# Decoder block on one core: first layer norm on pairs of batches, bias additions moved into self attention, and the query staging of cross attention issued from another queue

## The edit

- First stage: the statistics wait for each quarter of `x` by itself and no longer for the constants; the rows are normalised without a loop straight into `RES`; TensorE turns them in pairs of batches; ScalarE copies a pair at a time straight into `hsT_all`, without a loop.
- The additions of `bo` and `ln_b` move into GpSimd's self attention, one batch at a time, behind `mix_store`. The five small gate operations on VectorE move behind `take_v` of the first batch; GpSimd still waits for them before its first work of self attention.
- Variances for the second norm are formed in two portions between the VectorE loops of self attention (now three loops), the rest in the first cross batch; `EARLY` is 11, not 12.
- Last self batch: TensorE turns and projects the first queries one step earlier, ScalarE copies them ahead of `exps(b, 3)`.
- Start of cross attention on GpSimd: queries of batch 0 and keys and queries of batch 1 are split ahead of the two `root_res` calls that close self attention.
- All cross batches: SP, not ScalarE, writes the split queries to DRAM, ahead of the reads of the keys; the load of the next context moves behind the reads of the queries.

```diff
             for g in range(4):
                 sp.dma_start(X[:, 4 * g:4 * g + 4, :],
-                             t["x"][4 * g:4 * g + 4].rearrange("b s d -> s b d")).then_inc(x_in, 16)
+                             t["x"][4 * g:4 * g + 4].rearrange("b s d -> s b d")).then_inc(x_in[g], 16)
...
                     sp.dma_start(k_spread[b.u, :, c * P:c * P + P, :].rearrange("t p k -> p t k"), kparts[:, :, c, :]
                                  ).then_inc(k_out[c], 16)
-                if not first:
+                sp.wait_ge(q_split, b.n + 1)
+                for c in range(DC):
+                    sp.dma_start(q_spread[:, c * P:c * P + P, :].rearrange("t p s -> p t s"), qparts[:, :, c, :]
+                                 ).then_inc(q_out[c], 16)
+                if not first:
+                    if not isinstance(b.n, int):
+                        sp.compute_val((b.n + 1) * 16)
+                        sp.compute_val((b.n - 1) * H)
+                    sp.wait_ge(fill_set, 1)
                     sp.wait_ge(x2_done, (b.n - 1) * H)
-                if not last:
-                    load_context(b.next())
                 for c in range(DC):
                     sp.wait_ge(k_out[c], (b.n + 1) * 16)
...
+                if not last:
+                    load_context(b.next())
                 for k, (_, kp) in enumerate(TERMS):
                     sp.dma_start(kst[b.u][k * HD:(k + 1) * HD, H // 2:],
...
             pool.wait_ge(c_in, 5 * 16)
-            with pool.Fori(0, B // 2) as i:
-                for u in range(2):
-                    b = i * 2 + u
-                    pool.wait_ge(hs_ready[u], i + 1)
-                    pool.tensor_tensor(RES[:, at(b), :], hs[u][:].unsqueeze(1), bo_row[:].unsqueeze(1),
-                                       ALU.add).then_inc(hs_kept[u], 1)
-            with pool.Fori(0, B // 2) as i:
-                for u in range(2):
-                    b = i * 2 + u
-                    pool.tensor_tensor(X[:, at(b), :], X[:, at(b), :], lnb_row[:].unsqueeze(1),
-                                       ALU.add).then_inc(x_lnb, 1)
+            for u in range(2):
+                pool.wait_ge(hs_ready[u], B // 2)
+                pool.wait_ge(hs_turned[u], B // 4)
             pool.wait_ge(trig, 6)
+
+            def add_biases(b):
+                pool.tensor_tensor(RES[:, at(b.n), :], RES[:, at(b.n), :], bo_row[:].unsqueeze(1), ALU.add).then_inc(hs_kept, 1)
+                pool.tensor_tensor(X[:, at(b.n), :], X[:, at(b.n), :], lnb_row[:].unsqueeze(1), ALU.add).then_inc(x_lnb, 1)
...
                     mix_store(u, i)
+                    add_biases(Batch(i, u))
                     root_res(Batch(i - 1, u))
...
             split_keys(Batch(0, 0), True)
+            split_queries(Batch(0, 0))
             root_res(Batch(B // 2 - 1, 0))
-            split_queries(Batch(0, 0))
             add_xbo(Batch(0, 0))
+            split_keys(Batch(0, 1), False)
+            split_queries(Batch(0, 1))
             root_res(Batch(B // 2 - 1, 1))
-            split_batch(Batch(0, 1))
-            pool.wait_ge(s_ve, 3)
+            add_xbo(Batch(0, 1))
+            pool.wait_ge(s_ve, 4)
             pool.tensor_tensor(rstd[:, EARLY:B], ve[:, EARLY:B], neghalf[:, EARLY:B], ALU.pow).then_inc(s_rstd, 1)
...
-            with act.Fori(0, B // 2) as i:
-                for u in range(2):
-                    act.wait_ge(hs_turned[u], i + 1)
-                    act.wait_ge(lg_done[u], i)
-                    act.copy(hsT[u][:], bank[u][:, 0:DC * S].rearrange("p (c s) -> p c s", c=DC)).then_inc(hsT_ready[u], 1)
-                    act.wait_ge(hsT_ready[u], i + 1)
-                    act.copy(hsT_all[:, :, bass.ds((i * 2 + u) * S, S)], hsT[u][:]).then_inc(hsT_kept[u], 1)
+            for m in range(B // 2):
+                u = m % 2
+                act.wait_ge(hs_turned[u], m // 2 + 1)
+                act.copy(hsT_all[:, :, 2 * m * S:(2 * m + 2) * S], bank[u][:, 0:2 * DC * S].rearrange("p (c s) -> p c s", c=DC)
+                         ).then_inc(hsT_ready[u], 1)
...
-                        if n == 7:
-                            spread_queries(b.next())
...
-            turn_rows(w_ap, 2 * H)
+            first_turn(0)
+            for m in range(1, B // 2):
+                first_turn(m)
+                first_products(m - 1)
+            first_products(B // 2 - 1)
...
+            if last:
+                pe.wait_ge(xk_ready[0], DC)
+                turn_xrows(x0, None)
             turn_probs(b, 1)
             if not last:
                 proj_v(b.next())
             else:
-                pe.wait_ge(xk_ready[0], DC)
-                turn_xrows(x0, None)
+                proj_xq(x0)
...
+            for g in range(4):
+                dve.wait_ge(x_in[g], 16)
+                for b in range(4 * g, 4 * g + 4):
+                    dve.bn_stats(stat[:, b, :], X[:, b, :]).then_inc(s_stat, 1)
+            statistics(0)
+            all_rows()
             dve.wait_ge(c_in, 5 * 16)
-            dve.tensor_copy(ident16[:], ident[0:S, 0:S]).then_inc(consts, 1)
-            dve.wait_ge(x_in, 4 * 16)
-            all_stats(X)
-            statistics(0)
-            rows()
...
-            with dve.Fori(1, B // 2 - 1) as i:
-                self_batch(Batch(i, 1), False, False, True)
-                self_batch(Batch(i + 1, 0), False, False, True)
+            for lo, hi, seen in ((1, 4, 0), (4, 6, EARLIER), (6, 7, EARLY)):
+                if seen:
+                    variances(0 if seen == EARLIER else EARLIER, seen)
+                with dve.Fori(lo, hi) as i:
+                    self_batch(Batch(i, 1), False, False, True)
+                    self_batch(Batch(i + 1, 0), False, False, True)
```

More of the change, by code:

```diff
@@ L46 @@
 V_STEPS = (7, 9, 13)
-EARLY = B - 4
+EARLY = B - 5
+EARLIER = 6
 HALF = FF // 2
@@ L239, in decoder @@
         rows3 = nc.dram_tensor("rows3", (T + P, D), F32, kind="Internal").ap()
-        x_in, c_in, w1_in, w2_in, w3_in = sem("x_in"), sem("c_in"), sem("w1_in"), sem("w2_in"), sem("w3_in")
-        consts = sem("consts")
+        x_in = sems("x_in", 4)
+        c_in, w1_in, w2_in, w3_in = sem("c_in"), sem("w1_in"), sem("w2_in"), sem("w3_in")
+        consts, ident_kept = sem("consts"), sem("ident_kept")
         s_stat, s_mv, s_ve, s_rstd = sem("s_stat"), sem("s_mv"), sem("s_ve"), sem("s_rstd")
         hs_ready, hs_turned, hsT_ready, lg_done = sems("hs_ready"), sems("hs_turned"), sems("hsT_ready"), sems("lg_done")
-        hs_kept, hsT_kept = sems("hs_kept"), sems("hsT_kept")
+        hs_kept = sem("hs_kept")
         x_lnb = sem("x_lnb")
@@ L255, in decoder @@
         mix_step = sem("mix_step")
-        s_done, esc_done, s_read, max_done, exp_done = (sems("s_done"), sems("esc_done"), sems("s_read"),
-                                                        sems("max_done"), sems("exp_done"))
+        s_done, esc_done, s_read, exp_done = sems("s_done"), sems("esc_done"), sems("s_read"), sems("exp_done")
         p_turned, pT_ready, pv_done = sems("p_turned"), sems("pT_ready"), sems("pv_done")
@@ L427, in root @@
             def root(k):
-                pool.wait_ge(s_ve, k + 1)
+                pool.wait_ge(s_ve, k)
                 pool.tensor_tensor(rstd[:], ve[:], neghalf[:], ALU.pow).then_inc(s_rstd, 1)
@@ L438, in _ @@
                 pool.memset(xv[u][:, :, :, HD:], 0.0).then_inc(consts, 1)
-            pool.wait_ge(consts, 9)
+            pool.wait_ge(consts, 8)
             for u in range(2):
@@ L442, in _ @@
                 pool.memset(xv[u][:, :, :, HD:HD + 1], 1.0).then_inc(consts, 1)
-            pool.wait_ge(consts, 13)
-            root(0)
+            pool.wait_ge(consts, 12)
+            root(1)
             pool.wait_ge(c_in, 5 * 16)
-            with pool.Fori(0, B // 2) as i:
-                for u in range(2):
-                    b = i * 2 + u
-                    pool.wait_ge(hs_ready[u], i + 1)
-                    pool.tensor_tensor(RES[:, at(b), :], hs[u][:].unsqueeze(1), bo_row[:].unsqueeze(1),
-                                       ALU.add).then_inc(hs_kept[u], 1)
-            with pool.Fori(0, B // 2) as i:
-                for u in range(2):
-                    b = i * 2 + u
-                    pool.tensor_tensor(X[:, at(b), :], X[:, at(b), :], lnb_row[:].unsqueeze(1),
-                                       ALU.add).then_inc(x_lnb, 1)
+            for u in range(2):
+                pool.wait_ge(hs_ready[u], B // 2)
+                pool.wait_ge(hs_turned[u], B // 4)
             pool.wait_ge(trig, 6)
+            def add_biases(b):
+                pool.tensor_tensor(RES[:, at(b.n), :], RES[:, at(b.n), :], bo_row[:].unsqueeze(1), ALU.add).then_inc(hs_kept, 1)
+                pool.tensor_tensor(X[:, at(b.n), :], X[:, at(b.n), :], lnb_row[:].unsqueeze(1), ALU.add).then_inc(x_lnb, 1)
             def lone_keys(b, first):
@@ L496, in _ @@
                 mix_store(u, 0)
+                add_biases(Batch(0, u))
             with pool.Fori(1, B // 2) as i:
```

(107 more changed lines are left out.)

## What the kernel has to compute

```python
# x (16, 112, 256), ctx (16, 375, 192), 16 heads of 16
def _L0_attn_ref(hs, ...):            # hs = layernorm(x)
    q, k, v, eq, ek = heads of hs @ W.T + b
    attn = softmax(scale * q k^T + 0.5 * scale * decay * eq ek^T)
    amps   = sigmoid(hs @ amp_w.T + amp_b)
    phases = tanh(hs @ ph_w.T + ph_b) * pi
    sup    = v @ mix_w + mix_b
    mixed  = v + 0.3 * amps * cos(phases) * sup + 0.3 * amps * sin(phases) * roll(sup, 1)
    res = hs + (attn @ mixed) @ Wo.T + bo
    return layernorm(res) * ln_g + ln_b
x = x + _L0_attn_ref(layernorm(x), ...)
x = x + _L0_xattn_ref(layernorm(x), ctx, ctx, ...)   # softmax attention over 375 context rows
x = x + _L0_ffn_ref(layernorm(x), ...)               # 8 experts, the best 2 of each row
```

## Baseline

| what | value |
|---|---|
| median of 3 runs | 1050.91 us (1046.75 to 1056.75) |
| the profiled execution's own time | 1060.76 us |
| its span in the profile | 1058.3 us |
| PE busy over the span | 911.5 us (86%) |
| DVE, ACT, POOL busy | 559.6, 418.2, 376.1 us |
| first stage (span start to first self scores) | 0 to 63.6 us |
| self attention, then cross attention | to about 302 us, then to about 700 us |
| granted TensorE clock, 100 to 280 us | 1.00 |
| granted TensorE clock, 325 to 340 and 340 to 370 us | 0.71 and 0.50 |
| granted TensorE clock, 400 to 500 us | 0.97 |

### One profiled run, no edit

One profiled execution on the slowest core, in us unless ns is written; L12 is line 12 of the kernel. 1 busy time (PEld: TensorE's weight loads), 2 busy tenths in 40 slices (PEclk: granted clock), 3 DMA queues, 4 the chain that ended last, 5 costly groups with the idle time before them and its releaser, 6 DMA issues.

```text
span 1058.3 us, 22816 instructions
## 1 busy us (share of the span) xinstructions
PE 911.5 (86%) x6890; PEld 669.2 (63%) x6891; DVE 559.6 (53%) x1776; ACT 418.2 (40%) x980; POOL 376.1 (36%) x548
## 2 busy tenths in 40 slices
PE   0789999999866999998888999863699999999996
PEld 0667777777544666666666666653567667667764
DVE  3348777778726366667767667735422222222221
ACT  1735555455512344455555455521022323323321
POOL 3743434433523222234322234010134444444442
PEclk9979999999966588999999999965599999999998
DMA  9100000000043445445566554349824444444342
GB/s 219 22 1 2 0 1 0 0 0 0 0 97 82 99 88 117 100 96 107 123 122 124 99 96 107 76 150 390 299 70 109 118 119 110 108 127 113 105 128 44
DMA packets 72289, 99.61 MB, mean 94 GB/s; under 512 B 23096, under 2 KB 59464, under 8 KB 72232
## 3 DMA queue, kind: packets, MB, share of 16 engines
q1 hardware_dynamic: 50880, 85.43, 30.5%
q0 software_dynamic: 6720, 9.18, 5.3%
q10 hardware_dynamic: 14656, 4.59, 1.7%
HBM read 78.67 MB, written 20.49 MB: 94 GB/s over the span
## 4 chain that ended last, share of the span: by engine, by line
PE 56%; DVE 11%; issue 10%; POOL 10%; ACT 7%; DMA 2%; ACTq 1%; SPq 1%; DVEq 1%; POOLq 1%
PE banks L1180 11%; PE banks L1199 10%; PE banks L819 4%; PE banks L981 4%; POOL big L511 3%; POOL big L513 3%; PE banks L854 3%; PE banks L971 3%; PE banks L1191 3%; ACT big L628 2%; PE banks L1026 2%; POOL big L515 2%; PE banks L1014 2%; PE banks L994 2%; PE banks L866 2%
## 5 line engine op out<-in xcount | busy, mean ns | idle before, releaser
L1444 DVE TENSOR_REDUCE big<-banks 112x1 f32<-112x375 f32 x256 | 134.8, 542 | 86.7 <-PE banks L994 86.1
L678 ACT ACTIVATE big<-banks 125x336 f32<-125x336 f32 x256 | 110.6, 453 | 86.5 <-PE banks L1014 72.6
L1180 PE MATMUL banks<-big,xT 128*128 x280 | 127.9, 600 | 1.1 <-DVE xT L1635 0.6
L1199 PE MATMUL banks<-big,work 128*128 x560 | 126.8, 379 | 0.8 <-ACT work L777 0.8
L1643 DVE TENSOR_TENSOR work<-banks,work 128x512 f32<-128x512 f32 x70 | 45.3, 686 | 142.3 <-DMA work<-in_b 132.8
L511 POOL TENSOR_TENSOR big<-big 128x375 f32<-128x375 f32 (+1 forms) x48 | 38.7, 805 | 220.5 <-ACT big L706 219.7
L1014 PEld LDWEIGHTS banks<-big,work 108*125 108x125 bf16 x768 | 86.5, 146 | 42.3 <-ACT big L678 27.2
L1199 PEld LDWEIGHTS banks<-big,work 128*128 128x128 f32 x560 | 103.7, 190 | 14.2 <-issue 1.5
L994 PE MATMUL banks<-work,big 96*112 96x375 bf16 x256 | 92.0, 360 | 22.7 <-DVE big L1444 13.0
L772 ACT ACTIVATE work<-work 128x512 f32<-128x512 f32 x70 | 43.0, 630 | 170.0 <-DVE work L1643 170.0
L1014 PE MATMUL banks<-big,work 108*125 108x112 bf16 x768 | 90.3, 229 | 20.4 <-ACT big L678 20.3
(11 more groups left out here) (187 smaller groups left out, 1581.4 us busy)
## 6 DMA issues: line engine op xcount, KB each, us to landing
work<-in_b SPq DMA_DIRECT2D x35, 640.0 KB, 3.7
work<-k_spread SPq DMA_DIRECT2D x192, 93.8 KB, 3.4
big<-in_w SPq DMA_DIRECT2D x16, 1024.0 KB, 13.4
k_spread<-big SPq DMA_DIRECT2D x32, 281.2 KB, 3.2
big<-q_spread SPq DMA_DIRECT2D x96, 56.0 KB, 3.3
big<-in_ctxT SPq DMA_DIRECT2D x16, 281.2 KB, 3.5
q_spread<-big ACTq DMA_DIRECT2D x32, 84.0 KB, 2.7
X<-in_x SPq DMA_DIRECT2D x4, 448.0 KB, 5.6
```

Source lines behind the costliest of these rows:

```text
L678: act.activation(xprobT[n % 8][:], bank[2 + n % 2][0:KBS, 0:KB * S], ACT.Exp, scale=SCALE).then_inc(xexp_done, 1)
L1180: m = pe.matmul(bank[2 + k][:, :], xT[j.u][:, c, :], w1[:, at(e), c, k * HALF:(k + 1) * HALF].rearrange("p e f -> p (e f)"), start=(c == 0 ...
L1199: m = pe.matmul(bank[6 + j.u][:, 0:D], hidT[j.u][:, f, :], w2[:, at(e), f, :].rearrange("p e d -> p (e d)"), start=(f == 0), stop=(f == FC ...
L1444: dve.tensor_reduce(nmax_x[:, n:n + 1], bank[n % 2][0:S, 0:KV], AX.X, ALU.max, negate=True).then_inc(xmax_done, 1)
```

## Forecast, written ahead of the run

The prediction took waits in three places to lie on the path that sets the end: 1051 - 23 - 8 - 3 - 3 - 10 + 2 + 2 = 1008 us, range 990 to 1026 with 8 chances in 10.

## On the chip

The edit saved 3.5% of the run time.

The changed kernel took 1017.9 us in the median (1006.41 to 1028.28, 4 runs) against 1050.38 us before (4 runs); the ratio is 0.9653, with a 95% interval of 0.9604 to 0.9701. Timed again on another occasion it took 1012.4 us (1010.68 to 1027.32) against 1051.15 us, ratio 0.962 (0.9598 to 0.9641). The ratios leave out the changed kernel's slowest execution of each occasion (1028.28 and 1027.32 us), which count as slow, so they are not the quotients of the medians. Both medians lie in the range of the prediction, 4 to 10 us above its middle.

What follows compares the result with a forecast made beforehand.

Steps and rivals of the forecast that it cites:

- First stage, forecast minus 23: Before self attention: statistics run as x lands, so first self scores come near 40 us instead of 63.7, minus 23 us.
- plus 2 in self attention: Self attention: GpSimd takes two more additions a batch; plus 2 us for what VectorE loses.
- the first row would be normalised near 17 us: First stage: with statistics run as x lands, the first row comes at about 17 us instead of 23.2.
- the gate sum would stand near 25: First stage: sixteen rows at 0.42 us on VectorE take about 7 us, so the gate sum comes near 25, not 47.2.
- moving the gate operations would neither add nor save: First stage, behind the gate sum: the projections keep their length and the move neither adds nor saves much.
- the old ring: First stage before: sixteen batches pass VectorE, TensorE and two ScalarE copies, 1.5 us a batch, until the gate sum at 47.2.
- Start of cross attention, forecast minus 11: Start of cross attention: minus 8 us as TensorE's 6.2 us idle goes, with earlier staging; minus 3 from earlier first queries.
- ScalarE waits for queries that GpSimd splits only behind the last `root_res`: Start of cross attention: GpSimd sat 20.8 us before that root, second batch's splits behind it; TensorE idled 6.2 us.
- The clock, forecast minus 3: Around the start of cross attention: the clock, 0.50 from 340 to 370 us, may recover sooner, minus 3 us.
- Later cross batches, forecast minus 8 net: Some 13 later cross batches: gaps of about 1.1 us for ScalarE's query issue go, minus 10 us; 2 may come back.
- The return: Later cross batches: the later context load may give back 2 us of the 10 saved.
- The feared end above 1060 us: SP's transfer order starts each of 15 cross batches 4 us late: 60 us back, about 1066 us; slower given 0.02.

## Looking back

### Why the prediction held, and which of its steps did not

**The main cause.** The kernel went from 1050 us to 1012 to 1018 because TensorE waits less in three places, and for each a run shows what it is worth. The first stage put alone into the kernel before gave 17.6 us (1033.5 against 1051.2). Taking the issue of the split queries off ScalarE (with the context load moved behind the query reads) gave 10.5 us alone in the kernel before (1039.6 against 1050.1) and cost 20.8 us when it alone was undone in the changed kernel (1033.2 against 1012.4), or 15.3 us against the changed kernel's other median of 1017.9. GpSimd's old order at the start of cross attention, put back alone, cost 9.3 us (1021.7 against 1012.4), of which 7.8 us had built up before the second cross batch (cross batch 1 in what follows). One part's worth depends on the others: the changed kernel with only the issue back on ScalarE took 1033.2 us, no better than the first stage alone. Its start of cross attention was 8.4 us shorter than with the first stage alone, but cross batch 1 took 6.6 us more, at a granted clock of 0.51 against 0.74, and the later batches 5.3 us more.

**First stage, forecast minus 23, and plus 2 in self attention; measured minus 17.6 for both.** The step that the first row would be normalised near 17 us was right (16.4). The step that the gate sum would stand near 25, since a row costs 0.42 us on VectorE, was wrong: it started at 35.2. VectorE did write the 16 rows in 5.3 us, but TensorE then took 2.16 us for each of eight pairs, 0.80 for the transposes and 1.36 for eight products with 32 columns, and those stand behind one another on one engine. The kernel before hid this, as its ring was slower than TensorE. The step that moving the gate operations would neither add nor save was wrong the other way: from the start of the gate sum to the first self scores it was 16.5 us before (47.2 to 63.6) and 11.9 after (35.2 to 47.0), 4.6 less; in a second trace of the changed kernel it was 14.5, 2.0 less. Before, the first query projection was taken up only behind the five gate operations. TensorE stood still for 3.54 us in front of the key projection; in the changed kernel the pause was 0.79 us, in every trace. The sixteen matmuls behind it took 3.75 us before and 2.04 us in four of the six traces with the new first stage, but 3.75 us again in the other two. So the shorter pause is what the move gave, and the faster matmuls are the clock, which came with it in some executions only. The timeline of PE, before:

```profile
55.18 3.75 PE L819 MATMUL banks<-big 128*128 128x112 f32 x16 [3.54 <-DVE big L1289]
```

and after:

```profile
39.38 2.04 PE L817 MATMUL banks<-big 128*128 128x112 f32 x16 [0.79 <-DVE big L1270]
```

**Table loads.** Part of the old ring, which the prediction took as two copies a batch, was a table load in every turn of ScalarE's loop but the first. The timeline of ACT, before, has

```profile
26.03 1.28 ACT L611 ACT_TABLE_LOAD   x1
...
28.96 1.28 ACT L611 ACT_TABLE_LOAD   x1
```

eight in all on that line (1.28 us each), one of them ahead of the loop, though nothing but copies runs there. The seven inside the loop, 9.0 us in all, stand on the chain of waits. The unrolled loop after has none between its copies. No run removed the loads and nothing else, so their share of the gain is read from the chain and not measured. The Trainium skill gives about 1283 ns for a load, on its page "ScalarE: Activation LUTs", section "What ACT_TABLE_LOAD costs"; the trace has 1283 ns.

**Start of cross attention, forecast minus 11, measured minus 10.** That ScalarE waits for queries that GpSimd splits only behind the last `root_res` was right. From the first key projection to that of cross batch 1 it was 63.7 us before and 53.9 us in both traces of the changed kernel. Most of it is GpSimd's order: with that put back it was 62.4 us, and with the issue put back on ScalarE 56.5 us. SP's issue alone in the kernel before left it at 64.2 us. The 1.8 us between 62.4 and 64.2 are about what the earlier turn and projection of the first queries in the last self batch brought; no run took that part, or the variances in portions, by itself.

**The clock, forecast minus 3.** This term isn't shown. The same matmuls of cross batch 1 took 21.3 us at a granted clock of 0.91 in both traces of the changed kernel and 31.8 us at 0.53 before, which looks like 10 us. But the trace of before is of its kernel's slowest execution, and the kernel before with only the new first stage took 25.7 us there, at 0.74. What the changed kernel wins in batch 1 it can lose later: one batch of its second trace took 27.0 us at 0.81. Where the clock does show in the times is the issue put back on ScalarE. There cross batch 1 took 32.3 us at 0.51, and the 20.8 us that it cost are more than the 11 us of waits in the later batches and the 2.6 us at the start of cross attention; against executions of the changed kernel with a similar mean clock (1017.9 us) it cost 15.3 us, which those waits nearly fill.

**Later cross batches, forecast minus 8 net, measured some 10.6 in waits.** The cause was right: TensorE waited 14 times for ScalarE, 14.1 us in all, and that is 0.3 us once SP issues the queries. The return was sized at 2 us and measured 4.3 us of waits for the context where this part was put alone into the kernel before, and 3.3 and 3.6 us in the changed one. Loading the context earlier only swapped these for 4.1 us of waits for the queries.

**Self attention, forecast plus 2.** Nothing was lost: from the first self scores to the first key projection it was 218.2 us before, 217.0 us with the new first stage alone and 217.5 us in the changed kernel, where GpSimd was busy for 94.2 us in 190 us of it, against 76.0 in 191 before. The feared end above 1060 us did not come, as the transfers delayed on SP were waited for 4 us in all and not 4 us a batch.

**Why the sum came out.** In the second timing the whole gain was 38.7 us, where 43 were forecast. The new first stage with the additions in self attention gave 17.6 us of the 23 - 2 = 21 forecast for them. That leaves 21.1 us for the rest, where 8 + 3 + 3 + 8 = 22 were forecast. The removed waits make up 20.6 of these 21.1 us: 10 at the start of cross attention and 10.6 in the later batches. Nothing is left over for the clock's 3 us, and the later batches gave about as much more than forecast. That these two cancel is luck. The first median, 1017.9 us, lies 9.9 us above 1008, and the changed kernel's executions differ by more than that (1006.4 to 1028.3 us).

**What stays open.** Why the granted clock stays low for longer at the start of cross attention in some kernels isn't settled. Before and with the issue on ScalarE it stayed near the lower level while PE was busy for 99% of cross batch 1; in the other traces it rose within that batch. Each of these clocks is one execution, and no run changed the clock and nothing else. So it is also open how much of the 31.8 us before belongs to the kernel and how much to that execution. The Trainium skill says on its page "TensorE: Matmul & The Clock Gate", section "What's actually happening", that the half-rate state is the default and that activity releases it. The long pauses before cross batch 1 agree with the fall; the 32.03 busy of 32.31 us at 0.51 do not agree with the release, and the measurement decides.

### What to carry to other kernels

When a loop is unrolled or a ring of engines loosened, work out each engine's own cost of one turn: the second slowest engine sets the new pace, here TensorE with 2.16 us a pair where VectorE needed 0.7. An in-order compute engine should not issue a DMA that waits for a slower engine's result; a queue that computes nothing can hold that wait, and then the order of transfers on it decides which one is waited for. Judge the parts of a change both alone and by taking each out: here one part was worth 10.5 us one way and 20.8 us the other, some 5 us of the latter going with a lower granted clock.

### What the runs showed of the hardware

- A loop of nothing but copies on ScalarE carried a table load of 1.28 us in each turn but the first; the unrolled copies of the changed kernel had none.
- Operations of VectorE with two SBUF inputs took longer while GpSimd worked: the last gate product (112x256, f32) took 0.94 us before, beside GpSimd's additions, and 0.42 us after, where GpSimd waited. The Trainium skill names this contention for DVE instructions with two SBUF inputs on its page "GPSIMD Engine Reference", section "Specifications"; these two rows agree. The scalings beside it, with one SBUF input, slowed too: 0.59 and 0.70 us before, 0.28 and 0.29 after. The timeline of DVE, before:

```profile
52.17 0.70 DVE L1275 TENSOR_SCALAR big<-big 112x256 f32<-112x256 f32 x1
...
53.65 0.94 DVE L1278 TENSOR_TENSOR big<-big 112x256 f32<-112x256 f32 x1
```

and after:

```profile
44.28 0.29 DVE L1399 TENSOR_SCALAR big<-big 112x256 f32<-112x256 f32 x1
...
44.95 0.42 DVE L1402 TENSOR_TENSOR big<-big 112x256 f32<-112x256 f32 x1
```

- With PE busy 32.03 of 32.31 us the granted clock was 0.51, and the same matmuls took 21.3 us at 0.91 in another run.
